# Another order of ScalarE's work in the second step of a graph attention kernel

**Trace summary.** How to read it: one execution, slowest core, us unless ns; L and a number is a source line. 1 busy time by engine, 2 the same in 40 slices (tenths; PEclk the granted TensorE clock), 3 DMA queues, 4 the chain that set the end, 5 groups by cost and what they waited for, 6 DMA issues and landing times. The chain is left out here.

```text
span 2370.9 us, 34709 instructions
## 1 busy us (share of the span) xinstructions
PE 2020.5 (85%) x10274; PEld 1611.2 (68%) x10274; DVE 1545.7 (65%) x5398; ACT 1261.5 (53%) x1807; POOL 832.4 (35%) x2649
## 2 busy tenths in 40 slices
PE   5899995999999999859989898989889726149998
PEld 4677774777777778537767676766767515139997
DVE  4656557656556563147778787888878797754444
ACT  3333331333333332589888888888888843003333
POOL 0000000000000000155777777777677752133343
PEclk9999997999999999979999999999999868569999
DMA  4434442434444341311121212121121000218886
GB/s 125 94 79 103 87 103 52 93 80 100 91 104 94 78 98 51 114 46 49 51 69 45 79 57 67 58 64 58 64 61 64 21 14 12 100 55 203 212 211 147
DMA packets 121905, 198.52 MB, mean 84 GB/s; under 512 B 8704, under 2 KB 98624, under 8 KB 121408
## 3 DMA queue, kind: packets, MB, share of 16 engines
q1 hardware_dynamic: 110672, 181.20, 28.8%
q0 software_dynamic: 10992, 14.66, 4.1%
HBM read 144.67 MB, written 51.16 MB: 83 GB/s over the span
## 5 line engine op out<-in xcount | busy, mean ns | idle before, releaser
L796 ACT ACTIVATE AT<-bank 128x512 f32<-128x512 f32 (+1 forms) x364 | 197.6, 572 | 300.4 <-PE bank L641 299.8
L787 ACT COPY L<-bank 128x512 f32<-128x512 f32 (+1 forms) x416 | 191.0, 516 | 310.1 <-PE bank L737 310.0
L685 PE MATMUL bank<-far 128*128 128x257 f32 x1352 | 349.2, 391 | 0.0
L685 PE MATMUL bank<-X,far 128*128 128x257 f32 x1352 | 349.0, 387 | 0.0
L653 PE MATMUL bank<-Xa,AT 128*128 128x256 f32 x1352 | 325.1, 383 | 3.1 <-ACT AT L796 3.1
L653 PE MATMUL bank<-X,AT 128*128 128x256 f32 x1352 | 323.3, 380 | 0.0
L685 PEld LDWEIGHTS bank<-far 128*128 128x128 f32 x1352 | 249.5, 192 | 92.7 <-issue 59.2
L685 PEld LDWEIGHTS bank<-X,far 128*128 128x128 f32 x1352 | 246.4, 189 | 90.1 <-issue 56.9
L454 POOL MEMSET st<- 128x1 f32 x52 | 5.1, 98 | 857.1 <-ACT E L818 837.0
L653 PEld LDWEIGHTS bank<-Xa,AT 128*128 128x128 f32 x1352 | 249.8, 193 | 33.3 <-ACT AT L796 3.9
L641 PE MATMUL bank<-ident,E 128*128 128x128 f32 x1040 | 160.7, 283 | 129.9 <-DVE E L1113 97.7
(11 more groups left out here) (358 smaller groups left out, 3915.7 us busy)
## 6 DMA issues: line engine op xcount, KB each, us to landing
far<-in_adjT SPq DMA_DIRECT2D x104, 832.0 KB, 4.7
M<-in_W1e SPq DMA_DIRECT2D x59, 512.0 KB, 4.4
xg<-stat SPq DMA_DIRECT2D x24, 1170.0 KB, 13.0
E<-xg SPq DMA_DIRECT2D x59, 130.0 KB, 2.8
far<-in_W2e SPq DMA_DIRECT2D x1, 4096.0 KB, 12.1
far<-in_x SPq DMA_DIRECT2D x1, 3328.0 KB, 12.5
h_dram<-hb SPq DMA_DIRECT2D x26, 128.0 KB, 4.7
X<-in_x SPq DMA_DIRECT2D x26, 128.0 KB, 4.4
```

Source lines behind the costliest of these rows:

```text
L685: last = pe.matmul(psR[n % 2][:, 0:D + 1], adj[:, j // HALF, j % HALF, :], (X0 if n < T else Xf1)[:, j, :], start=(j == 0), stop=(j == T - 1))
L787: act.copy(L[:, :].rearrange("p (j s n) -> p j s n", s=2, n=P)[:, g0:g0 + n, side, :], psL[side][:, 0:n * P].rearrange("p (j n) -> p j n", ...
L796: act.activation(AT[:, n % NAT, 0:w, :], psT[n % 2][:, 0:w * P].rearrange("p (y n) -> p y n", y=w), ACT.Relu).then_inc(t_ev, 1)
```

**Starting point.**

| | us |
|---|---|
| time, median of 3 runs | 2373.31 (2372.48 to 2375.12) |
| time of the profiled execution | 2372.92 |
| its span | 2370.9 |
| from 1400 to 1600 us: TensorE busy | 179.83 |
| ScalarE busy | 171.39 |
| VectorE busy | 164.98 |
| GpSimd busy | 146.90 |

**Reference program.**

```python
for n in range(2):                       # two steps
    q, k = Xa @ W1.T @ W2.T, Xa @ W3.T
    probs = softmax(q @ k.T)             # 3327 x 3327
    A = probs with the smallest entries beyond 90% of each row's mass zeroed, rows rescaled
    Xf = R @ Xf                          # R: adjacency plus identity, rows scaled to 1
    Xa = A @ Xa
    Z = Z + Xf @ U1[n].T + Xa @ U2[n].T
x = x + layernorm(X + Z)
# then a feed-forward layer, 8 experts, the best 2 of each row, on layernorm(x)
```

**Change tried.** In ScalarE's stream for the second step, the same calls are made in another order. No other engine's stream and no wait is edited. The copy of turned rows (`take_normal`) moves behind the queries and the third probe's mass. The last AT eviction (g = 6) comes before the first probe's mass, then the ramp, then the first logits, then the first probe's count, and the rest of the logits and of the second probe follow in the order below.

```diff
                         if g == 0 and there(k - 5):
                             second_odds(k - 5)
-                        if g == 1 and there(k - 4):
-                            take_normal(k - 4)
                         if g == 1 and there(j):
                             queries(1, j)
                         if g == 1 and there(k + 2):
                             probe_mass(k + 2, 2)
+                        if g == 1 and there(k - 4):
+                            take_normal(k - 4)
                         if g == 2 and there(k - 1):
                             take_rows(1, k - 1)
                         if g == 3 and there(k + 2):
                             probe_count(k + 2, 2)
                         if g == 3 and there(k + 3):
                             exponentials(1, k + 3)
-                        if g == 5 and there(k + 3):
-                            probe_mass(k + 3, 0)
+                    if there(k + 3):
+                        probe_mass(k + 3, 0)
+                    if there(k + 1):
+                        steep(k + 1)
+                    if there(j):
+                        take_logits(1, j, 0)
                     if there(k + 3):
                         probe_count(k + 3, 0)
                     if there(j):
-                        take_logits(1, j, 0)
-                    if there(k + 1):
-                        steep(k + 1)
+                        take_logits(1, j, 1)
                     if there(j):
-                        take_logits(1, j, 1)
+                        take_logits(1, j, 2)
                     if there(k + 3):
                         probe_mass(k + 3, 1)
                     if there(j):
-                        take_logits(1, j, 2)
+                        take_logits(1, j, 3)
                     if there(k + 3):
                         probe_count(k + 3, 1)
-                    if there(j):
-                        take_logits(1, j, 3)
```

**Estimate beforehand.** No engine was taken as full: ScalarE, TensorE and VectorE run in lockstep, and small waits set the pass of about 38.3 us. About 22 us from 18 full passes and 4 from both ends gave 2373 - 26 = 2347 us, range 2328 to 2365.

**Outcome.** The kernel now needs 3.3% more time.

The changed kernel took 2451.84 us (median of 4 runs, 2451.79 to 2451.98) against 2372.98 us before: ratio 1.0331, 95% interval 1.0313 to 1.0349. It is 79 us slower.

A forecast was written before the change was run, and what follows sets the result against it.

The forecast's parts named there:

- Moving the copy of turned rows: ScalarE, second step: third probe starts about 3.7 us earlier, one TensorE wait for AT goes; pass 1.2 us less, about 22 us.
- The new tail trades two short stalls for one of about 1 us: End of ScalarE's pass: order steep, logits, first count swaps two short logits stalls for one; worth perhaps 0.3 us.
- The passes at both ends give 4 us more: Passes at both ends, lacking the turned rows or the logits: perhaps 4 us more gained.
- The way to the other side: GpSimd's step before the second probe falls beside VectorE's masking pass: net 1.6 us lost in 18 passes, 2402 us; slower 0.09.
- The rival: The way to the other side: GpSimd's step beside VectorE's masking pass, 2373 + 29 = 2402 us; slower 0.09.

**Why the prediction was wrong.**

**What set the measured time.** The kernel is 79 us slower because the new order of the tail (the last eviction of AT, the turned attention weights, the ramp, the logits and the first two probes, which end ScalarE's part of each pass) lets TensorE wait 2.1 to 6.1 us in one piece for the first AT eviction of the next pass. A pass is one turn of the second step's loop over tiles, about 38.2 us before the change, numbered from 0; passes 6 to 23 are full, as they have the turned rows. From pass 8 on two costs account for it. Behind each such wait TensorE works at half clock for 3 to 6 us, which costs 1.4 to 3.0 us a pass. And in passes 13 to 23 VectorE's masking pass, a 3.7 us instruction over the whole row, starts before GpSimd has computed the second probe's threshold; one GpSimd instruction then takes 3.8 us, and ScalarE waits 2.5 to 2.7 us. With 1.28 us of useless products in TensorE's wait, passes 8 to 12 fell from 39.2 to 37.7 us; with the masking pass 2.3 us later as well, passes 13 to 23 fell from 42.6 to 37.6 us. The sums close: 37.7 us, 2.7 of ScalarE's wait and 1.6 lost at half clock make 42.0, where one late pass took 42.05; with 2.8 lost they make 43.2, where the next took 43.20. What neither run removes is 0.9 us of each full pass against the 36.8 us of the kernel with the copy moved alone, and most of the loss in the first eight passes; their cause is open. So is which move within the tail makes TensorE's wait long: with the first count alone put back ahead of the first logits the kernel took 2456.11 us, with the last logits alone put back behind the second count 2449.02.

**"Moving the copy of turned rows (ScalarE's copy of the normalised rows that TensorE has turned) behind the third probe takes 1.2 us off each of 18 full passes, 22 us": right in its mechanism.** The step was that ScalarE's third probe starts without standing behind a copy that waits 3.4 us, and that TensorE loses one of its two waits for AT in a pass. With that move alone the kernel took 2347.8 us, 26 us less than before, and its waits for AT were one of 1.0 us a pass, where there had been a second of 1.2 to 1.3. Full passes took 36.8 us where about 37.1 were forecast: each gained 1.44 us, 26.0 us in 18 of them. That 2347.8 us also meets the forecast total of 2347 is luck: 4 us of that forecast were to come from the passes at both ends, where this move gained 0.2 us, and some from the tail.

**"The new tail trades two short stalls for one of about 1 us, worth perhaps 0.3 us a pass": wrong, and the step that failed.** With the tail reordered and the copy left in place the kernel took 2489.46 us, 116 us more than before. The forecast added up the engines' work and waits at full clock. It missed that the place of a wait matters as well as its sum: before, TensorE waited 0.6, 0.9, 1.0 and 1.3 us, with work between, and kept 2.4 GHz; after, it waited 0.7, 0.8 and 2.28 us, about the same sum, the last two with 1.09 us of transposes between, and the next products ran at 1.2 GHz, which cost 1.73 us. With 1.28 us of useless products put into that wait, the clock stayed at 1.00 and the pass fell from 39.2 to 37.70 us. No full pass of the kernel before showed the clock falling, though its first three passes did: 0.78 to 0.84, with TensorE at 0.50 behind waits of 8.7 to 12.9 us for the logits.

**"The passes at both ends give 4 us more": wrong.** The first eight passes lost 24 us together (278.95 to 302.56 us). From pass 2 on TensorE waits 3.3 to 4.1 us for AT there, with half clock behind, and in passes 1 to 6 ScalarE waits 3.6 to 5.0 us for the third probe's threshold. With the last logits alone put back behind the second probe's count, the second of these waits went from passes 1 to 5, and the eight passes took 296.06 us, with nearly all of the gain in passes 1 and 2; with TensorE's wait partly filled, the clock rose in some of them and they took 300.06 us. Each wait seems to hide behind the other. Both were not taken away together here, so how the 24 us divide is left open.

**The way to the other side: right mechanism, undersized and held too unlikely.** It was named: the first count ends later, and GpSimd's step meets the masking pass, where one tiny instruction takes over 3 us. It was priced at 1.6 us in 18 passes, 29 us, at a chance of 0.09. Measured, it struck in 11 passes, which are 4.5 us longer than before. Of that the collision itself is ScalarE's wait of 2.5 to 2.7 us; it stretches TensorE's wait to 6.1 us, and the time lost at half clock from 1.4 or 1.7 us a pass to between 1.6 and 3.0. The rival's margin could have been read: in the kernel before, the threshold was written at 1577.19, and the long instruction began at 1577.81, 0.6 us later.

**What to carry to other kernels.**

Judge each move of a reorder by itself: here the copy's move alone gave 26 us and the tail's new order alone took 116, and the 79 us of both together said neither. When waits of TensorE are gathered into one, ask whether the clock holds over the longest, and look for it in the granted clock of the stretch behind it. And when a step of GpSimd on the critical chain ends a few tenths of a us before a long two-operand pass of VectorE, treat the distance as a resource: here a step that met the pass took 3.78 us instead of 0.34, and ScalarE waited 2.7 us for it.

**What the runs showed that was not expected.**

From pass 13 on, VectorE enters its masking pass sooner after its last small operation. The rows of the kernel after for passes 12 and 15:

```profile
1455.21 3.69 DVE L1113 SCALAR_TENSOR_TENSOR QK<-M,lev,QK 128x3327 f32<-128x3327 f32 x1 [3.00 <-issue]
```

```profile
1577.32 3.68 DVE L1113 SCALAR_TENSOR_TENSOR E<-M,lev,E 128x3327 f32<-128x3327 f32 x1 [0.81 <-issue]
```

The same code leaves 3.0 to 3.4 us in passes 8 to 12 and 0.8 us from pass 13 on, after the change, with the copy moved alone, with the wait filled and in both kernels with one swap undone. (After the change it is 0.8 us in pass 7, too.) In the kernel before, the wait for the ramp covers it from pass 13 on (1.5 to 2.0 us idle). These 2.2 us are what brought the masking pass onto GpSimd's step and split the changed kernel's passes into 39.2 and 42.6 us. In the filled kernel, with VectorE held back by 2.34 us there, the passes of 42.6 us were gone. Why the gap shrinks at that tile no run here tells; a loop that is normally skipped stands in it.

Second, useless work on two engines, 1.28 us on TensorE and 2.34 us on VectorE a pass, made the changed kernel 56 us faster (2451.84 to 2395.42 us).
